# A token embedding, attention and expert-choice kernel: twelve projection buffers, value loads moved to SP's queue, one root per chunk, and another step order on TensorE

## The chip, the cores and the metric

The kernel runs on one core of one Trainium2 chip. The metric is the device time of one launch in microseconds (us), the median of several launches. What the change does is read from one profiled execution, whose span is the time from its first to its last recorded instruction.

## What is computed

4096 tokens (2 x 2048) are embedded by a factored table, pass one attention layer and one expert-choice feed-forward layer. All is float32.

```python
h = einsum('bsr,re->bse', A[x], B)            # A: 50257 x 64, B: 64 x 256
n = layernorm(h)                              # 256 channels, no scale
Q, K, V = (n @ W.T + b  for q, k, v)          # 16 heads of 16
# the einsums sum over d and run the softmax over the 16 heads of the same token:
# every token has its own 16 x 16 score matrix
out = softmax(Q K^T / 4) V ;  h = h + out.reshape(2, 2048, 256) @ Wo.T + bo
# experts: 48 experts, each takes its best 128 tokens of layernorm(h)
vals, idx = top_k((xf @ Wr.T).T, 128);  w = softmax(vals)
y = (gelu(xg @ W1 + b1) @ W2 + b2) * w ;  h = h + scatter_add(idx, y)
```

In the kernel the 4096 tokens are 8 chunks of 512 (CH = 512, NC = 8). Within a chunk the attention is done by small matmuls of 128x32 against 128x64 operands, 64 for the scores and 64 for the values of each half chunk.

## The kernel before

Five engines run one program each, in order, and meet through semaphores. The work has three stages: embedding and attention over the chunks (to about 285 us), output projection, router and the choice of tokens (to about 375 us), and 48 experts (to the end). The change touches the first stage alone, and the few waits with which the next stage begins.

The first stage is a software pipeline over steps c = 0 .. 10 (`embed_chunks`, LAG = 3). In step c there are up to three parts of work: `front` embeds chunk c, `proj` projects chunk c - 1 to q, k and v in six pieces n = 0 .. 5 (`proj_half(n)` on TensorE, `bias_half(n)` on ScalarE), and `attend` does the attention of chunk c - 3. Steps 0 to 2 have no attention, steps 3 to 7 have all three parts ("full steps"), step 8 has projection and attention, steps 9 and 10 attention alone.

A chunk goes this way. POOL gathers its rows of A (L476, four gathers of 128 rows, into eight slots of `rows_sb`). TensorE transposes a pair of them (L603), VectorE copies the result (L1138), TensorE multiplies by B (L611) into `bank[0]`, and ScalarE copies that to `h_sb` (L911, `h_copy`), one buffer for both halves of a chunk. POOL stores it to DRAM (L343); SP does for chunk 0. VectorE takes mean and variance (L1143, L1147), ScalarE the root (L915, `root`), VectorE the reciprocal (L1169) and the scaled rows (L1172, `pair_norm`), TensorE transposes them (L616) and ScalarE copies them (L920, `xT_copy`). All this is done twice per chunk, j = 0 and 1. The projection (L641) is evicted with its bias by ScalarE (L942 for n < 4, L946 for n = 4 and 5) into `qkv_sb`, which has two buffers. A buffer is free when the store of two pieces ago has landed:

```python
if n >= 2:
    sc.wait_ge(s_qkv_st[n - 2], 16 * (c + 1))
else:
    wait_from_first(sc, s_qkv_st[n + 4], 16 * c)
```

POOL issues the store of each piece (L495). In the step after, the chunk is loaded again in the layout of the attention: SP loads keys (L388, eight transfers into `k_bd[cp]`) and queries (L394, eight into `q_op`, of which there is one buffer; the wait for the scores of the chunk before stands ahead of the last key load), ScalarE issues the eight value loads (L998, `load_v`), four after `xT_copy` 0 and four after `xT_copy` 1.

The attention of a half chunk is: scores on TensorE (L659), less the row's maximum on VectorE (L1185, L1188), exponentials on ScalarE (L953), sums, reciprocals and the product on VectorE (L1193, L1195, L1197), transposes (L667), two copies on ScalarE (L962), the value product (L679), a copy on VectorE (L1202), transposes (L688), and a copy to `y_t` on ScalarE (L971).

TensorE's order in a full step is: rows 0, proj 0, embed 0, scores 0, proj 1, scores 1, rows 1, normed rows 0, proj 2, embed 1, prob transpose 0, proj 3, value 0, prob transpose 1, proj 4, value 1, normed rows 1, out transpose 0, proj 5, out transpose 1.

Of the kernel before, what the change touches and what calls it, by code (L numbers as in the profile page):

```python
# [49 lines left out]
def tower_kernel(nc, ids, A, B, WqT, WkT, WvT, WoT, bqkv, bo, WrT, W1, b1T, W2, b2T, out):  # L50
# [27 lines left out]
    with ctx:  # L78
# [29 lines left out]
        rstd = sb("rstd", [P, 2])  # L108
        rows_sb = sb("rows_sb", [P, 2 * TC, RANK])
# [14 lines left out]
        h_sb, at = carve(work, at, 2 * E)  # L124
        h_sb = h_sb.rearrange("p (k e) -> p k e", k=2)
        xa, at = carve(work, at, 2 * RANK)
# [10 lines left out]
        qkv_sb, at = carve(work, at, 2 * CH)  # L137
        qkv_sb = qkv_sb.rearrange("p (k t) -> p k t", k=2)
# [101 lines left out]
        s_h_st0 = sem("s_h_st0")  # L240
        s_h_st = sem("s_h_st")
# [9 lines left out]
        s_qkv_st = [sem(f"s_qkv_st{n}") for n in range(6)]  # L251
# [87 lines left out]
        def store_h(eng, c, j):  # L339

            eng.wait_ge(s_h_sb, 2 * c + j + 1)
            for v in range(2):
                eng.dma_start(h_rows[c, :, 2 * j + v:8:4, :], h_sb[G * v:G * v + G, :, :]).then_inc(  # L343
                    s_h_st0 if c == 0 else s_h_st, 16)

        LAG = 3

        def operand_source(c, w, t):
            return qkv_dram[bass.ds(c, 1), w, :, G * t:G * t + G]
# [19 lines left out]
        def _(sp):  # L369
# [9 lines left out]

            def load_k(c, cp):  # L380


                sp.wait_ge(s_qkv_st[2], 16 * (c + 1))
                sp.wait_ge(s_qkv_st[3], 16 * (c + 1))
# [6 lines left out]
            def load_q(c, cp):  # L391

                for u in range(8):
                    sp.dma_start(q_op[D * u:D * u + D, H * (u // 4):H * (u // 4) + H, :],  # L394
                                 operand_source(c, 0, u).rearrange("c (h d) g -> (c d) h g", d=D)).then_inc(s_qk[cp], 16)
                    if u == 0:
                        wait_from_first(sp, s_pv, 2 * (c - 1))

# [3 lines left out]
            def sp_step(c, cp, front, project, attend):  # L402
# [14 lines left out]
            sp.wait_ge(s_h_st, 32 * (NT // 2 - 2))  # L417
# [44 lines left out]
        def _(pool):  # L462
# [6 lines left out]
            def gather(t):  # L469
# [4 lines left out]
                if t >= 2 * TC:  # L474
                    pool.wait_ge(s_xn, (t - 2 * TC) // 2 + 1)
# [16 lines left out]
            def store_qkv(c, n):  # L492

                pool.wait_ge(s_qkv_sb, 6 * c + n + 1)
                pool.dma_start(qkv_dram[c, n // 2, (n % 2) * P:(n % 2) * P + P, :], qkv_sb[:, n % 2, :]  # L495
                               ).then_inc(s_qkv_st[n], 16)

            def store_and_gather(c, j):

                if 0 < c < NC:  # L500
                    store_h(pool, c, j)
                if c + 2 < NC:
                    for k in range(2):
                        gather((c + 2) * TC + 2 * j + k)
# [10 lines left out]
            for n in (4, 5):  # L515
                pool.wait_ge(s_qkv_st[n], 16 * NC)
            pool.wait_ge(s_h_st, 32 * (NT // 2 - 2))
            pool.wait_ge(s_xT_sb, NT // 2)
# [75 lines left out]
        def _(pe):  # L594
# [18 lines left out]
            def xn_transpose(c, j):  # L613
                pe.wait_ge(s_xn, 2 * c + j + 1)
                wait_from_first(pe, s_xT_sb, 2 * c + j)
                pe.transpose(bank[1][:, 0:P], xa[:, :], ident[:, :]).then_inc(s_xT, 1)  # L616
# [15 lines left out]
            def project(c, cp, n):  # L632

                if n == 0:
                    if c == 0:
                        pe.wait_ge(s_bw_sb, 2)
                    pe.wait_ge(s_xT_sb, 2 * c + 2)
# [65 lines left out]
            def pe_step(c, cp, front, proj, attend):  # L703
# [6 lines left out]
                if front:  # L710
                    rows_transpose(c, cp, 0)
                proj_half(0)
                if front:
                    embed(c, 0)
                if attend:
                    scores(c - LAG, 1 - cp, 0)
                proj_half(1)
# [6 lines left out]
                if front:  # L724
                    rows_transpose(c, cp, 1)
                    xn_transpose(c, 0)
                proj_half(2)
                if front:
                    embed(c, 1)
# [9 lines left out]
                if front:  # L739
                    xn_transpose(c, 1)  # L740
                if attend:
                    out_transpose(c - LAG, 1 - cp, 0)
                proj_half(5)
# [159 lines left out]
        def _(sc):  # L903
            def h_copy(c, j):
                sc.wait_ge(s_h, 2 * c + j + 1)
                wait_from_first(sc, s_xn, 2 * c + j)
                if isinstance(c, int) and c < 2 and 2 * c + j <= 2:
                    wait_from_first(sc, s_h_st0, 32 * (2 * c + j))
                else:
                    sc.wait_ge(s_h_st, 32 * (2 * c + j - 2))  # L910
                sc.activation(h_sb[:, :, :].rearrange("p k e -> p (k e)"), bank[0][:, :], ACT.Identity).then_inc(s_h_sb, 1)  # L911
# [5 lines left out]
            def xT_copy(c, cp, j):  # L917
                sc.wait_ge(s_xT, 2 * c + j + 1)
                wait_from_first(sc, s_qkv, 6 * (c - 1))
                sc.activation(xaT[:, cp, j, :], bank[1][:, 0:P], ACT.Identity).then_inc(s_xT_sb, 1)  # L920
# [9 lines left out]
            def bias_add(c, n):  # L930

                k = n % 2
                sc.wait_ge(s_qkv, 6 * c + n + 1)
                if isinstance(c, int) and c == 0 and n == 0:
                    sc.wait_ge(s_w, 16 * 4)
                if n >= 2:
# [554 lines left out]
```

## Time and profile before

| | |
|---|---|
| median of 3 runs | 671.89 us (670.22 to 672.89) |
| the profiled execution's own time | 671.72 us |
| its span | 669.9 us |
| TensorE busy / VectorE / ScalarE / POOL | 523.8 / 316.5 / 269.7 / 236.7 us |
| mean granted TensorE clock | 0.906 of full speed |

The launch is 1.8 us longer than the span. Busy times are sums over the whole span, over stages that have little to do with each other: what the first stage is bound by has to be read from stretches of it. A granted clock of 1.00 is 2.4 GHz, one of 0.50 is 1.2 GHz; a stretch between them has spent time at both.

### The profile page before, as it was taken

Reading aid. Unit: us, or ns where it says so; the run is one execution under the profiler, and the core shown is the slowest. Engines: PE = TensorE matmul, PEld = TensorE weight load, DVE = VectorE, ACT = ScalarE, POOL = GpSimd, SP = SyncE. Lnnn points to the kernel's source line nnn. Section 1 sums busy time; section 2 is a strip of 40 time slices with the busy share of each in tenths; the row PEclk is TensorE's granted clock in tenths of the full one; section 3 lists DMA queues with packets and bytes.
Section 4 is the critical chain, followed back from the end, with each engine's and each line's share of the span. In section 5 each row is a group of like instructions: output and inputs, shape, how many; then the busy total and the mean of one; then the engine's idle time right before and its main releaser. Section 6 shows DMA issues by size and latency. Waiting matters only on the chain.

```text
span 669.9 us, 14924 instructions
## 1 busy us (share of the span) xinstructions
PE 523.8 (78%) x5314; PEld 428.7 (64%) x5314; DVE 316.5 (47%) x859; ACT 269.7 (40%) x644; POOL 236.7 (35%) x248
## 2 busy tenths in 40 slices
PE   1466768878777778799910179999999999999993
PEld 0222455556545657666500069999999999999992
DVE  6342345362644441767799833333333343434332
ACT  2133365555646543355410024444444444444441
POOL 7555333233111122033400043545444545354422
PEclk9966788989988899999975569999999999999998
DMA  3137587856768664167689727999999999993322
GB/s 104 25 106 190 146 150 124 141 127 128 140 117 138 131 114 86 46 207 227 211 315 387 268 56 216 291 289 287 291 271 300 287 278 286 295 277 62 52 26 23
DMA packets 115826, 120.85 MB, mean 180 GB/s; under 512 B 58688, under 2 KB 79040, under 8 KB 115776
## 3 DMA queue, kind: packets, MB, share of 16 engines
q1 hardware_dynamic: 82944, 86.05, 44.2%
q0 software_dynamic: 15424, 29.90, 19.1%
q10 hardware_dynamic: 17408, 4.20, 4.4%
q8 instruction: 36, 0.59, 0.4%
q14 instruction: 14, 0.11, 0.1%
HBM read 88.66 MB, written 31.46 MB: 179 GB/s over the span
## 4 chain that ended last, share of the span: by engine, by line
PE 65%; DVE 15%; ACT 6%; issue 5%; ACTq 4%; DMA 3%; POOL 1%; POOLq 0%; DVEq 0%
PE att_ps L829 26%; PE att_ps L679 7%; PE proj_ps L842 7%; PE proj_ps L699 5%; PE att_ps L659 4%; ACTq L998 4%; DVE y_t L1303 3%; PE bank L819 3%; PE bank L611 2%; PE att_ps L766 2%; PE proj_ps L641 2%; DMA qkv_dram<-work 2%; ACT prob_t L962 2%; PE proj_ps L850 2%; PE bank L863 1%
## 5 line engine op out<-in xcount | busy, mean ns | idle before, releaser
L829 PE MATMUL att_ps<-work,big 128*128 128x128 f32 x1536 | 189.2, 277 | 0.0
L829 PEld LDWEIGHTS att_ps<-work,big 128*128 128x128 f32 x1536 | 183.0, 194 | 1.4 <-issue 0.2
L1105 ACT ACTIVATE work<-att_ps,y_t 128x128 f32<-128x128 f32 x384 | 109.4, 368 | 150.2 <-PE att_ps L829 150.1
L582 POOL DMA_INDIRECT out<-work,y_t x48 | 75.9, 1582 | 133.8 <-DVE work L1406 43.4
L568 POOL DMA_INDIRECT work<-xn_dram,y_t x48 | 47.5, 989 | 73.2 <-DVE y_t L1364 55.1
L1393 DVE TENSOR_SCALAR work<-proj_ps,y_t 128x128 f32<-128x128 f32 x96 | 29.3, 346 | 91.1 <-PE proj_ps L842 88.9
L679 PE MATMUL att_ps<-big,prob_t 128*32 128x64 f32 x1024 | 55.6, 398 | 15.3 <-ACT prob_t L962 15.3
L495 POOL DMA_DIRECT2D qkv_dram<-work x48 | 28.1, 588 | 107.6 <-ACT work L942 58.2
L679 PEld LDWEIGHTS att_ps<-big,prob_t 128*32 128x32 f32 x1024 | 49.1, 155 | 21.8 <-issue 12.1
L641 PE MATMUL proj_ps<-work 64*128 64x256 f32 x192 | 40.1, 499 | 26.1 <-ACT work L946 19.8
L1143 DVE BATCH_NORM_STATS2 bn<-work 128x6 f32<-128x256 f32 x64 | 28.2, 482 | 58.8 <-ACT work L911 58.3
L1401 DVE TENSOR_SCALAR work<-proj_ps,y_t 128x256 f32<-128x256 f32 x48 | 23.2, 484 | 64.2 <-PE proj_ps L850 45.8
L842 PE MATMUL proj_ps<-work,big 128*64 128x128 f32 x768 | 52.5, 279 | 0.0
L659 PEld LDWEIGHTS att_ps<-big 128*32 128x32 f32 x1024 | 43.2, 179 | 9.1 <-issue 9.1
L659 PE MATMUL att_ps<-big 128*32 128x64 f32 x1024 | 47.8, 371 | 0.0
L942 ACT ACTIVATE work<-proj_ps,bqkv_sb 128x512 f32<-128x512 f32 x32 | 32.6, 1020 | 36.1 <-PE proj_ps L641 18.7
L842 PEld LDWEIGHTS proj_ps<-work,big 128*64 128x64 f32 x768 | 40.9, 136 | 5.8 <-issue 0.2
L476 POOL DMA_INDIRECT rows_sb<-A,ids_sb x32 | 31.6, 989 | 36.2 <-DVE work L1172 29.7
L527 POOL TENSOR_TENSOR work<-work,b_sb 128x512 f32<-128x512 f32 x16 | 22.2, 1392 | 61.3 <-DMA out<-work 27.6
L641 PEld LDWEIGHTS proj_ps<-work 64*128 64x128 f32 x192 | 16.9, 213 | 41.0 <-issue 29.0
L1202 DVE COPY prob_xn<-att_ps 128x512 f32<-128x512 f32 x16 | 11.0, 689 | 39.8 <-PE att_ps L679 39.8
L611 PE MATMUL bank<-b_sb,work 128*128 128x512 f32 x32 | 25.1, 876 | 4.2 <-DVE work L1138 4.2
(155 smaller groups left out, 685.7 us busy)
## 6 DMA issues: line engine op xcount, KB each, us to landing
big<-W SPq DMA_DIRECT2D x48, 1024.0 KB, 6.3
qkv_dram<-work POOLq DMA_DIRECT2D x48, 256.0 KB, 3.1
big<-W SPq DMA_DIRECT2D x48, 256.0 KB, 7.8
big<-qkv_dram SPq DMA_DIRECT2D x128, 64.0 KB
big<-qkv_dram ACTq DMA_DIRECT2D x64, 64.0 KB, 4.0
work<-h_dram SPq DMA_DIRECT2D x16, 256.0 KB, 3.0
out<-work SPq DMA_DIRECT2D x16, 256.0 KB, 3.0
xn_dram<-work SPq DMA_DIRECT2D x16, 256.0 KB, 2.2
```

The lines of the kernel that those rows point to most:

```text
L476: pool.indirect_dma_start(out=rows_sb[:, k, :], out_offset=None, in_=A, in_offset=bass.IndirectOffsetOnAxis(ap=ids_sb[:, col:col + 1], axis=0)
L568: pool.indirect_dma_start(out=xg[:, e % 4, :], out_offset=None, in_=xn_dram, in_offset=bass.IndirectOffsetOnAxis(ap=tok_idx[:, e:e + 1], a ...
L582: pool.indirect_dma_start(out=out, out_offset=bass.IndirectOffsetOnAxis(ap=rows, axis=0), in_=y_sb[:, e % 4, :], in_offset=None, compute_o ...
L611: pe.matmul(bank[0][:, :], rowsT[:, :], b_sb[:, :], start=True, stop=True).then_inc(s_h, 1)
L641: last = pe.matmul(proj_ps[:, k, 0:E], bw_sb[r, n * P:(n + 1) * P], xaT[r, cp, :, :].rearrange("p j t -> p (j t)"), start=True, stop=True)
L659: last = pe.matmul(att_ps[32 * q:32 * q + 32, 2 * cp + half, at:at + 4 * H], q_op[:, :, g], k_bd[cp][:, :, g], start=True, stop=True)
L679: last = pe.matmul(att_ps[32 * q:32 * q + 32, 2 * cp + half, at:at + 4 * D], prob_t[:, half, be, 2 * q + a, :, :].rearrange("p b h -> p (b ...
L699: last = pe.matmul(bank[2 + k][:, n * E:(n + 1) * E], att_sb[k][:, h, n, :], wo_sb[:, h, :], start=(h == 0), stop=(h == NH2 - 1))
L829: last = pe.matmul(h_bank[2 * k + half][:, q * P:(q + 1) * P], w1[:, h, ss, mh * P:(mh + 1) * P], xgT[:, k, h * P:(h + 1) * P], start=(h = ...
L842: last = pe.matmul(bank[2 + k][KO * v:KO * v + KO, h * P:(h + 1) * P], w2[:, ss, mh, :], act[:, k, MH * ss + mh, :], start=(mh == 0), stop ...
L942: sc.activation(to.rearrange("p (a t) -> p a t", a=2), proj_ps[:, :, 0:E], ACT.Identity, bias=bqkv_sb[:, n:n + 1]).then_inc(s_qkv_sb, 1)
L1105: last = sc.activation(act[:, k, n, :], h_bank[2 * k + half][:, q * P:(q + 1) * P], ACT.Gelu, bias=b1_sb[:, bass.ds(e * SUB * MH + n, 1)])
```

## The change

- `qkv_sb` has twelve buffers, one for each of the six pieces of two chunks, in a part of `big` that this stage leaves unused. ScalarE's wait is then for a store of two chunks ago. The stores' semaphores are split by chunk parity.
- `load_v` goes from ScalarE to SP, behind `load_k` and `load_q`.
- The normalisation of a chunk is done once, not twice: one root (L915) of 128x4, one reciprocal and one product on VectorE (`scale_rows` in place of `pair_norm`), two transposes in a row (`row_transpose`) and one copy of 128x256 (`xT_copy`). The product is a tensor_tensor with a broadcast factor where it was two tensor_scalar.
- `h_sb` has two buffers, one for each half, with semaphores of their own. The embedding's copy no longer waits for the store of the half before nor for its normalisation.
- The step orders of TensorE, ScalarE and VectorE are other ones. TensorE: rows 0, scores 0, embed 0, proj 0, rows 1, scores 1, embed 1, proj 1, proj 2, prob transpose 0, proj 3, value 0, prob transpose 1, proj 4, value 1, out transpose 0, row transpose, proj 5, out transpose 1.
- POOL does the four gathers of chunk c + 1 at the start of step c; before, it did those of chunk c + 2 in step c, two after each of two stores.
- In step 1 the four memsets of `v_bd[1]` on VectorE stand together behind the first row copy; before, two stood behind each `pair_norm`.

The diff, cut to its core:

```diff
-        h_sb, at = carve(work, at, 2 * E)
-        xa, at = carve(work, at, 2 * RANK)
+        h_sb, at = carve(work, at, 4 * E)
+        xa, at = carve(work, at, 4 * RANK)
-        qkv_sb, at = carve(work, at, 2 * CH)
+        qkv_sb = big[:, 4 * KV + 2 * H * G:4 * KV + 2 * H * G + 12 * CH].rearrange("p (k t) -> p k t", k=12)
...
@@ sync
             def load_q(c, cp):
+                sp.wait_ge(s_qkv_st[cp][0], 16 * (c // 2 + 1))
+                sp.wait_ge(s_qkv_st[cp][1], 16 * (c // 2 + 1))
...
+            def load_v(c, cp):
+                sp.wait_ge(s_qkv_st[cp][4], 16 * (c // 2 + 1))
+                sp.wait_ge(s_qkv_st[cp][5], 16 * (c // 2 + 1))
+                for n in range(8):
+                    w, u = n // 4, n % 4
+                    sp.dma_start(v_bd[cp][H * n:H * n + H, D * u:D * u + D, :],
+                                 operand_source(c, 2, 2 * u + w)...).then_inc(s_v[cp], 16)
...
                     load_k(c - 2, cp)
                     load_q(c - 2, cp)
+                    load_v(c - 2, cp)
...
@@ gpsimd
                 if t >= 2 * TC:
-                    pool.wait_ge(s_xn, (t - 2 * TC) // 2 + 1)
+                    pool.wait_ge(s_xn, t // TC - 1)
...
-            for c in range(NC + 1):
+            for c in range(1, NC + 1):
+                if c + 1 < NC:
+                    for t in range(TC):
+                        gather((c + 1) * TC + t)
                 for n in range(6):
-                    if c > 0:
-                        store_qkv(c - 1, n)
-                    if n in (0, 2):
-                        store_and_gather(c, n // 2)
+                    store_qkv(c - 1, n)
+                    if c < NC and n in (0, 2):
+                        store_h(pool, c, n // 2)
...
@@ tensor
+            def row_transpose(c):
+                pe.wait_ge(s_xn, c + 1)
+                wait_from_first(pe, s_xT_sb, c)
+                for j in range(2):
+                    last = pe.transpose(bank[1][:, j * P:(j + 1) * P],
+                                        xa[:, 2 * j:2 * j + 2, :].rearrange("p k r -> p (k r)"), ident[:, :])
+                last.then_inc(s_xT, 1)
...
@@ scalar
             def h_copy(c, j):
                 sc.wait_ge(s_h, 2 * c + j + 1)
-                wait_from_first(sc, s_xn, 2 * c + j)
...
+                wait_from_first(sc, s_bn, 4 * (c - 1) + 2 * j + 2)
...
-            def root(c, j):
-                sc.wait_ge(s_mv, 4 * c + 2 * j + 2)
-                sc.activation(std[:, j, :], mean_var[:, j, :, 1], ACT.Sqrt, bias=eps[:, :]).then_inc(s_std, 1)
+            def root(c):
+                sc.wait_ge(s_mv, 4 * c + 4)
+                sc.activation(std[:, :, :], mean_var[:, :, :, 1], ACT.Sqrt, bias=eps[:, :]).then_inc(s_std, 1)
...
@@ bias_add
-                if n >= 2:
-                    sc.wait_ge(s_qkv_st[n - 2], 16 * (c + 1))
-                else:
-                    wait_from_first(sc, s_qkv_st[n + 4], 16 * c)
-                to = qkv_sb[:, k, :]
+                if c >= 2:
+                    sc.wait_ge(s_qkv_st[c % 2][n], 16 * (c // 2))
+                to = qkv_sb[:, 6 * (c % 2) + n, :]
...
@@ vector
+            def scale_rows(c, cp):
+                wait_from_first(dve, s_xT, c)
+                dve.wait_ge(s_std, c + 1)
+                dve.reciprocal(row_rstd[:, :], std[:, :, :].rearrange("p j k -> p (j k)")).then_inc(s_rstd, 1)
+                dve.wait_ge(s_rstd, c + 1)
+                dve.tensor_tensor(xa[:, :, :], rows_sb[:, cp * TC:cp * TC + TC, :],
+                                  row_rstd[:, :].unsqueeze(2).to_broadcast([P, TC, RANK]), ALU.mult).then_inc(s_xn, 1)
```

The new orders of a step are, with the parts that a step has: ScalarE: h_copy 0, bias 0, exponentials 0, h_copy 1, bias 1, bias 2, exponentials 1, copies of prob 0, bias 3, copies of prob 1, root, bias 4, y_out 0, xT_copy, bias 5, y_out 1. VectorE: rows copy 0, less_max 0, stats 0, rows copy 1, less_max 1, sums 0, stats 1, sums 1, attended 0, scale_rows, attended 1.

## Rows read from the trace of the kernel before

**Rows 1.** The page, busy time over the span: engine, us, share, instructions.
```profile
PE 523.8 (78%) x5314; PEld 428.7 (64%) x5314; DVE 316.5 (47%) x859; ACT 269.7 (40%) x644; POOL 236.7 (35%) x248
```

**Rows 2.** Windows by step: length, each engine's busy us, clock, DMA share, GB/s.
```profile
52.72:72.07 19.35, 11.39 (x33) 4.30 (x33) 3.65 (x18) 6.32 (x14) 9.78 (x14) 0.59 0.76 198
72.07:101.23 29.16, 22.89 (x305) 16.16 (x305) 12.91 (x30) 15.80 (x24) 10.15 (x14) 0.85 0.71 139
...
160.58:188.98 28.40, 22.17 (x306) 16.23 (x305) 14.01 (x30) 16.84 (x25) 6.14 (x10) 1.00 0.78 137
...
218.45:240.61 22.16, 18.17 (x297) 14.52 (x298) 7.73 (x12) 12.18 (x17) 2.77 (x5) 0.92 0.71 139
```

**Rows 3.** Waits from 30 to 260 us: who, on whom, total us, times, longest.
```profile
PE proj_ps L641 <- ACT work L946: 19.8, 9, 3.0
...
ACT work L946 <- DMA qkv_dram<-work: 6.4, 2, 3.5
```

**Rows 4.** Chain that ended last, step 6: start us, us, what.
```profile
160.58 1.05 PE bank L611 x2
161.64 2.97 PE att_ps L659 x52
...
170.74 0.63 ACTq L998
...
174.71 3.42 DVE prob_xn L1197
...
180.11 3.46 PE att_ps L679 x51
...
188.28 0.70 PE proj_ps L641 x4
```

**Rows 5.** Timeline of ScalarE and VectorE, step 6: start, us, instruction.
```profile
171.47 0.69 ACT L942 ACTIVATE work<-proj_ps,bqkv_sb 128x512 f32<-128x512 f32 x1 [2.06 <-issue]
...
172.06 0.59 ACT L911 ACTIVATE work<-bank 128x512 f32<-128x512 f32 x1
...
172.54 0.63 ACT L953 ACTIVATE prob_xn<-prob_xn 128x512 f32<-128x512 f32 x1
...
173.06 1.18 ACT L962 ACTIVATE prob_t<-att_ps 64x512 f32<-64x512 f32 x2
```

**Rows 6.** Chain that ended last, step 8, second scores to first probability transpose.
```profile
222.01 3.01 PE att_ps L659 x53
...
228.22 0.68 PE att_ps L667 x4
```

**Rows 7.** Timeline of the first 30 us: start, us, engine, instruction.
```profile
14.21 0.45 PE L603 MATMUL bank<-ident,rows_sb 128*128 128x128 f32 x1 [0.78 <-ACT work L911]
...
15.91 5.61 DVE L1172 TENSOR_SCALAR work<-rows_sb,rstd 128x64 f32<-128x64 f32 x2
...
17.81 3.62 POOL L490 MEMSET big<- 128x1024 f32 x4
...
27.98 4.80 PE L628 MATMUL att_ps<-work 128*128 128x256 f32 x12 [0.47 <-ACT work L924]
```

**Rows 8.** Timeline of step 1.
```profile
38.43 0.91 DVE L1223 MEMSET big<- 128x1024 f32 x1 [0.16 <-issue]
...
40.62 2.08 PE L611 MATMUL bank<-b_sb,work 128*128 128x512 f32 x2 [0.93 <-DVE work L1138]
...
45.35 1.23 PE L641 MATMUL proj_ps<-work 64*128 64x256 f32 x4 [1.51 <-ACT work L942]
```

**Rows 9.** Timeline of step 6: the second scores, then SP's query loads.
```profile
165.18 3.02 PE L659 MATMUL att_ps<-big 128*32 128x64 f32 x64
...
168.62 4.49 SPq L394 DMA_DIRECT2D big<-qkv_dram  x8
```

**Rows 10.** DMA issues by line: KB each, median us from issue to landing.
```profile
big<-qkv_dram ACTq DMA_DIRECT2D x64, 64.0 KB, 4.0
```

**Rows 11.** The page, costliest groups: xcount | busy us, mean ns | idle before, releaser.
```profile
L476 POOL DMA_INDIRECT rows_sb<-A,ids_sb x32 | 31.6, 989 | 36.2 <-DVE work L1172 29.7
```

More of the change, by code:

```diff
@@ L239, in tower_kernel @@
         s_h_sb = sem("s_h_sb")
-        s_h_st0 = sem("s_h_st0")
-        s_h_st = sem("s_h_st")
+        s_h_st0 = [sem(f"s_h_st0{j}") for j in range(2)]
+        s_h_st = [sem(f"s_h_st{j}") for j in range(2)]
         s_bn = sem("s_bn")
@@ L250, in tower_kernel @@
         s_qkv_sb = sem("s_qkv_sb")
-        s_qkv_st = [sem(f"s_qkv_st{n}") for n in range(6)]
+        s_qkv_st = [[sem(f"s_qkv_st{n}_{k}") for n in range(6)] for k in range(2)]
         s_qk = [sem(f"s_qk{k}") for k in range(2)]
@@ L611, in embed @@
                 pe.matmul(bank[0][:, :], rowsT[:, :], b_sb[:, :], start=True, stop=True).then_inc(s_h, 1)
[L613 to L616, printed above, removed]
+            def row_transpose(c):
+                pe.wait_ge(s_xn, c + 1)
+                wait_from_first(pe, s_xT_sb, c)
+                for j in range(2):
+                    last = pe.transpose(bank[1][:, j * P:(j + 1) * P],
+                                        xa[:, 2 * j:2 * j + 2, :].rearrange("p k r -> p (k r)"), ident[:, :])
+                last.then_inc(s_xT, 1)
             def factor_times_weights():
@@ L711, in pe_step @@
                     rows_transpose(c, cp, 0)
+                if attend:
+                    scores(c - LAG, 1 - cp, 0)
+                if front:
+                    embed(c, 0)
                 proj_half(0)
                 if front:
[L714 to L717, printed above, removed]
+                    rows_transpose(c, cp, 1)
                 if attend:
@@ L1011, in act_step @@
                 if is_last(c):
-                    for n in (4, 5):
-                        sc.wait_ge(s_qkv_st[n], 16 * NC)
-                    sc.wait_ge(s_rowsT, NT // 2)
+                    for k in range(2):
+                        for n in (4, 5):
+                            sc.wait_ge(s_qkv_st[k][n], 16 * (NC // 2))
+                    sc.wait_ge(s_xn, NC)
                     lay_pair(0, 0)
@@ L1027, in act_step @@
                 if front:
-                    xT_copy(c, cp, 0)
-                if 0 <= c - 2 < NC:
-                    load_v(c - 2, cp, 0)
+                    h_copy(c, 1)
+                bias_half(1)
                 bias_half(2)
-                if front:
-                    h_copy(c, 1)
                 if attend:
@@ L1036, in act_step @@
                     prob_t_copy(c - LAG, 1 - cp, 0)
-                if front:
-                    root(c, 1)
                 bias_half(3)
@@ L1041, in act_step @@
                     prob_t_copy(c - LAG, 1 - cp, 1)
+                if front:
+                    root(c)
                 if is_last(c):
@@ L1219, in dve_step @@
             def dve_step(c, cp, front, proj, attend):
-                def zero_v(part):
-                    if isinstance(c, int) and c == 1:
-                        dve.memset(v_bd[1][:, part * 16:part * 16 + 16, :], 0.0).then_inc(s_zero1, 1)
                 if front:
                     rowsT_copy(c, 0)
-                    pair_stats(c, 0)
-                    pair_norm(c, 0)
-                zero_v(0)
-                zero_v(1)
+                if c == 1:
+                    for part in range(4):
+                        dve.memset(v_bd[1][:, part * 16:part * 16 + 16, :], 0.0).then_inc(s_zero1, 1)
                 if attend:
```

117 lines of the change are left out of this document (42 added, 75 removed).

## The prediction, made before the change was run

> **What bounds the kernel now.** I read the page first: TensorE is busy for 78% of the span, ScalarE for 40% [rows 1], but that is a mean over three stages, and the change touches only the first. So I cut the first stage into its steps, from the end of one step's first projection piece to the next one's [rows 2]. The five full steps (3 to 7) run from 72.07 to 218.45 us, 146.4 us in all or 29.3 us each, and TensorE works 22 to 24 us of each, at a granted clock of 0.85 to 1.00. The DMA engines are 0.71 to 0.78 busy. No engine is full: a full step is a chain of hand-overs, and TensorE stands idle for 6 to 7 us of it. The waits say on whom: nine times TensorE's projection waited for ScalarE's L946, 19.8 us together, and L946 itself waited twice, 6.4 us together, for a store to land [rows 3]. The chain of step 6 says why L946 is late: ScalarE's queue issues value loads (L998) at 0.63 us each (one row of eight [rows 4]). They come in two trains of four, 2.5 us each. The first stands between xT_copy 0 and bias 2, so exponentials 1 and the copies of prob are behind it. The second stands ahead of y_out 0 and bias 5, and the next step's first projection starts only behind bias 5. In that chain the step passes through both trains.
>
> **The new full step, put on a clock.** I set up one full step in TensorE's new order, time 0 at its row transpose. Durations are of steps 6 and 8: scores 3.0, embed 1.05, a projection piece 0.70, value product 3.46 [rows 4], four transposes 0.68 [rows 6], one transpose about 0.3 (a quarter of that and the drain), bias 0.69, h_copy 0.59, exponentials 0.63, the pair of prob copies 1.18 [rows 5]; a hand-over between engines costs about 0.1.
> Rows 0, scores 0, embed 0, proj 0: to 5.2. Rows 1 waits for h_copy 0 in the same bank (4.6 to 5.2) and ends at 5.6; scores 1 ends at 8.65, call it S. Meanwhile VectorE has done less_max 0, stats 0 and rows copy 1 in the three us of scores 1, and ScalarE bias 0 and exponentials 0, its table load included.
> Behind S: embed 1 to 9.9, proj 1 to 10.6, bias 1 to 11.35, proj 2 (which waits for it) to 12.2. VectorE needs 3.2 us from the end of the second scores to the first probability transpose (222.01 + 3.01 to 228.22) [rows 6], so this is ready at 11.85 and runs behind proj 2, to 12.9. Bias 2 ends at 12.95, exponentials 1 at 13.6, the prob copies at 14.9. Value 0 ends at 18.4, transpose 1 at 19.1, its copies at 20.3, value 1 at 23.85. Then out transpose 0, row transpose (two), proj 5 and out transpose 1, 0.6 to 0.7 each: 26.5. Proj 3 and 4 lie in the gaps ahead of the value products.
> Forecast 26.5 against 29.3 us: 2.8 less, five times, 14.0 us at these digits, 13.9 from 146.4 - 132.5. Below, the step cannot be less than TensorE's own work, 22.2 to 23.7 us in these steps [rows 2]; above, a hidden hand-over or two would give 28.
>
> **What lies beside the path.** Root (its table load is the one that root 1 had), reciprocal and scale_rows fall into value 1. In step 6 a VectorE product over SBUF that began in a value product lasted 3.42 us, to that product's end (L1197 at 174.71; value 0 ended at 178.1) [rows 4]. I take the same for scale_rows: it ends with value 1 at 23.9, out transpose 0 runs until 24.5, so the row transpose is not late; attended 1, queued behind it on VectorE, ends at 24.8, and out transpose 1 needs it at 25.8. Cost nothing, with 1 us to spare; without that cover up to 1 us a step. ScalarE's root ahead of bias 4 costs 1.6 us with the table load in a stretch of 3.5: nothing. One root, one reciprocal and one copy fewer save busy time off the path: nothing. The twelve buffers remove the store waits; in full steps that is already counted in the 2.8, as the new clock has no wait for a store.
> POOL: four gathers stand ahead of the stores, 0.99 us each [rows 11] and about 0.3 between them, and wait for scale_rows of the step before. They run from the last 2 us of a step to about 4 us into the next; the first store behind them is due at 6. Nothing.
> SP now issues 24 loads a step. From S: the last key load, eight queries, eight values, 17 at about 0.6 (8 in 4.49 [rows 9]), to S + 10; then seven keys once the store of piece 3 has landed, about S + 14 to S + 19, and the next S is at S + 26.5. It has 7 us to spare. It loads queries before values, so the queries go out as early as before.
>
> **Start.** Before, VectorE's L1172 began at 15.91 and lasted 5.61 us, beside POOL's memsets, which ended at 21.43; the second embedding stood behind it [rows 7]. In the new order rows copy 1 is no longer behind a product, only behind stats 0: embed 1 runs from 15.6 to 17.7 (2.08 at the low clock [rows 8]), h_copy, stats and root end at 19.9. For scale_rows beside the memsets there is no row; the nearest, L1172, would hold it until 21.5, undisturbed it ends at 20.6. I take 21.5. Two transposes, the factor's own transposes and their copy, 2.0, put the factor matmuls (L628, 4.80 [rows 7]) at 23.5 to 28.3, against 32.8: 4.5 us less, 5.4 at the other end, 3 if stats too are slowed.
> The Trainium skill, page "SBUF — State Buffer", section "SBUF: two separate sides", says that VectorE and GpSimd lock a shared port pair, and that a VectorE instruction with two SBUF inputs is shut out only by a GpSimd instruction that reads SBUF. A memset reads nothing; by that rule the product ends at 20.6 and the sum would be 0.9 lower. The row of L1172 agrees with the lock, no row shows the exception.
>
> **Steps 1 and 2.** From the factor's end to the start of the scores of step 3. Before: 32.8 to 72.07, 39.3 us. New, at the low clock (0.59 in step 2 [rows 2]; projection 1.23, embed 2.08 [rows 8]). Step 1: embed 0 and proj 0 to 2.5; the four memsets of 0.91 [rows 8] hold VectorE until 5.0 and with it stats 0 and rows copy 1, so embed 1 ends at 8.5; then five projections that alternate with their bias, about 1.95 each, to 18.2. That step loses about 2 us by the memsets' new place and gains the waits for stores. Step 2: embed 0 19.1 to 21.2, proj 0, rows 1, stats, embed 1 to 25.5, and again five pieces to 35.1. 39.3 - 35.1 = 4.2 us less; bounds 1 (memsets slowed by POOL, a hand-over more) to 8 (below).
>
> **Step 8 and on.** Before 22.16 from behind the first projection; new 22.9 with it, as neither train nor store is on its path: 0.7 more. Steps 9 and 10 keep their order. SP's loads for the next stage go out 5 us later, behind the last values, and their sum is wanted only in step 10, some 9 us later: nothing.
>
> **Sum.** 13.9 + 4.5 + 4.2 - 0.7 = 21.9 us. The profiled execution took 671.7, span 669.9; the median is 671.9, the same within 0.2. 671.9 - 21.9 = 650.0 us.
>
> **Rivals.**
> *A new wait in the full step* (0.15). The section from S to value 0 has four hand-overs between TensorE and ScalarE in a row (bias 1, bias 2, exponentials 1, copies), with 0.1 to spare. If h_copy 1 or a bias, which writes SBUF beside TensorE's reads, takes longer, value 0 moves. 1.5 us a step: 28.0, 657.5 us.
> *TensorE's clock rises in the early steps* (0.13). Granted 0.59 in step 2, with TensorE busy for 11.4 of 19.4 us [rows 2]; the new step does the same work in 17. At the high clock a projection is 0.53 shorter and an embedding 1.0, for 10 of the 12 and 3 of the 4 on the path about 8 us less: 642. The Trainium skill, "TensorE: Matmul & The Clock Gate", "Part 1: The HAM clock gate", says that activity releases the throttle; by it a denser step is a likelier one to run at the high level. Against it: 0.59 to 0.68 busy is still thin.
> *Queries late, slower than before* (0.04). `q_op` has one buffer. Its loads go out when scores 1 of a step is done, and scores 0 of the next step wants them. The change pushes scores 1 back in the step and pulls scores 0 forward: the window was from 168.2 [rows 9] to behind the embedding that starts step 7 (188.98 + 2.08 at the low clock [rows 4, 8]), about 22.8 us; it becomes 26.5 - 8.65 = 17.85. The step is 8.65 + the landing time if that is longer. At 20.6 us the gain of the full steps is gone; it decides at 22.2, where five steps are 1.6 us longer each and eat the 8 us of the other parts; at 25, 33.65 a step, the kernel takes 650 + 5 x 7.15 = 686. The last query is issued 5 us behind S, value loads landed in a median 4.0 [rows 10]: about 10 us. I see no reason for double that, even at a DMA share of 0.71 x 29.3 / 26.5 = 0.79.
> *No change* (0.03): the trains gone, VectorE or DMA bound at once at 29 us a step, and the start's gain lost to the memsets: 669.
> *TensorE packed fully* (0.05): 25 us a step, 642.5.
>
> **Numbers.** My forecast has 0.60: 643 to 656 around 650. The range 641 to 660 takes in the new wait, the clock and the packed step, and leaves out 0.07 for the two rivals above it and some for the ends. 0.5% (3.4 us) is about what a measurement can tell here. Faster by more than that 0.93, within it 0.03, slower 0.04.
>
> **What would show it.** Right: no L998 on ScalarE's queue; no wait of ScalarE for a store; steps of 26 to 27 us between the first row transposes; TensorE's projection no longer waiting for L946; L628 near 23.5. Wrong: scores 0 waiting for a load into `big`; value 0 later than S + 6.5; L1138 of step 1 behind 6 us of memsets; a clock under 0.9 in full steps.

## The result: 5.3% faster, more than forecast

| | before | after |
|---|---|---|
| median | 671.93 us (4 runs) | 636.16 us (634.96 to 637.61, 4 runs) |
| span of the profiled execution | 669.9 us | 633.3 us |

The ratio is 0.9471, 95% interval 0.944 to 0.9503: 35.8 us less, where 21.9 were forecast and the range ended at 641. The direction was right, the size was not. (The profiled execution took 635.14 us, 1.0 less than the median, so its misses below add up to 14.8 us and not to 13.8.)

The page of the kernel after, engine shares, the slices and the clock (columns as in [rows 1]):

```profile
PE 518.2 (82%) x5314; PEld 426.4 (67%) x5314; DVE 309.4 (49%) x827; ACT 274.5 (43%) x628; POOL 235.6 (37%) x248
...
PE   2578898898898688998000799999999999999993
...
PEclk9965999999998899999655699999999999999997
```

TensorE's total busy time fell by only 5.6 us (523.8 to 518.2), so most of the gain is idle time. The change touches the first stage, the left half of the slices. To place it, I cut the first stage where the forecast had cut it. Windows of the kernel after: end of the factor matmuls to the start of step 3, the five full steps one by one, step 8 (columns as in [rows 2]):

```profile
26.52:58.92 32.40, 22.60 (x64) 8.34 (x63) 9.63 (x32) 12.18 (x24) 14.87 (x23) 0.64 0.59 167
58.92:83.97 25.05, 22.29 (x307) 16.33 (x305) 13.46 (x26) 15.94 (x22) 9.82 (x14) 0.92 0.73 178
83.97:107.91 23.94, 21.24 (x306) 15.52 (x305) 12.85 (x26) 16.67 (x24) 9.88 (x14) 1.00 0.59 160
107.91:133.05 25.14, 22.45 (x306) 16.52 (x305) 15.48 (x26) 18.63 (x24) 9.70 (x14) 1.00 0.57 152
133.05:157.41 24.36, 21.66 (x306) 15.85 (x305) 14.13 (x26) 17.69 (x24) 10.61 (x14) 1.00 0.57 156
157.41:181.90 24.49, 21.80 (x307) 15.82 (x305) 13.70 (x26) 17.50 (x24) 5.95 (x10) 1.00 0.59 159
181.90:203.91 22.01, 18.91 (x298) 14.69 (x297) 8.01 (x12) 15.18 (x18) 3.23 (x6) 0.92 0.51 142
```

| stretch, us | before | forecast | after | miss |
|---|---|---|---|---|
| start to end of factor matmuls | 32.8 | 28.3 | 26.5 | 1.8 |
| to the start of step 3 | 39.3 | 35.1 | 32.4 | 2.7 |
| five full steps | 146.4 | 132.5 | 123.0 | 9.5 |
| step 8 | 22.2 | 22.9 | 22.0 | 0.9 |
| step 9 to the end | 429.3 | 429.3 | 429.4 | -0.1 |
| span | 669.9 | 648.1 | 633.3 | 14.8 |

(The marks between the stretches are the end of a step's first projection before, and its first row transpose in the forecast and after, so the misses compare like with like.) A full step is 24.6 us, not 26.5, down from 29.3. One window over all five shows of what kind the gain is. Kernel before, then kernel after:

```profile
72.07:218.45 146.38, 114.35 (x1523) 81.32 (x1525) 68.22 (x149) 82.71 (x120) 41.90 (x62) 0.90 0.70 132
```

```profile
58.92:181.90 122.98, 109.44 (x1523) 80.04 (x1521) 69.62 (x130) 86.42 (x110) 45.96 (x66) 0.98 0.61 161
```

The same 1523 matmuls. TensorE's idle time fell from 32.0 to 13.5 us (18.5 us), and its busy time from 114.4 to 109.4 (4.9 us), because the granted clock rose from 0.90 to 0.98. Before, TensorE stood idle for 2.7 us ahead of the first projection of a step, and the embedding behind that wait took 2.00 us in the chain of steps 4 and 7, where it takes 1.05 at the full clock:

```profile
101.23 2.00 PE bank L611 x2
...
188.98 2.00 PE bank L611 x2
```

It was not so behind every such wait: the first embeddings of steps 5 and 6 took 1.55 and 1.12. TensorE's own work, which the forecast took as the floor of a step (22.2 to 23.7 us), fell with it to between 21.2 and 22.5.

The waits of the kernel after, 58 to 183 us, show what is left on TensorE (columns as in [rows 3]):

```profile
PE att_ps L693 <- ACT prob_t L971: 8.2, 10, 1.0
...
PE proj_ps L655 <- ACT big L951: 3.9, 5, 0.8
```

Before each value product it waits 0.65 to 1.0 us for the prob copies, and once a step 0.8 us for bias 1. From these steps the waits of [rows 3], for L946 and for stores to land, are gone.

### The profile page after: what moved, and what is told of

Its sections match the earlier page's. It is cut to its first block, busy times and chain, and to the rows that moved or that the text cites. A ratio compares the mean times of both kernels' runs of the same rounds, so it can differ in the third digit from the quotient of the medians.

```text
span 633.3 us, 14853 instructions
## 1 busy us (share of the span) xinstructions
PE 518.2 (82%) x5314; PEld 426.4 (67%) x5314; DVE 309.4 (49%) x827; ACT 274.5 (43%) x628; POOL 235.6 (37%) x248
## 4 chain that ended last, share of the span: by engine, by line
PE 76%; DVE 12%; ACT 5%; issue 4%; DMA 1%; POOLq 0%; POOL 0%; DVEq 0%; ACTq 0%
PE att_ps L842 27%; PE att_ps L693 9%; PE proj_ps L855 7%; PE att_ps L673 7%; PE proj_ps L713 5%; PE proj_ps L655 4%; DVE y_t L1280 3%; PE bank L622 3%; PE bank L832 3%; ACT prob_t L971 2%; PE att_ps L779 2%; PE proj_ps L863 2%; PE bank L876 2%; ACT big L951 1%; PE att_ps L702 1%
## 5 line engine op out<-in xcount | busy, mean ns | idle before, releaser
L1093 ACT ACTIVATE work<-att_ps,y_t 128x128 f32<-128x128 f32 x384 | 109.4, 368 | 149.8 <-PE att_ps L842 149.8
L1370 DVE TENSOR_SCALAR work<-proj_ps,y_t 128x128 f32<-128x128 f32 x96 | 29.3, 347 | 92.5 <-PE proj_ps L855 92.5
L511 POOL DMA_DIRECT2D qkv_dram<-big x48 | 26.9, 560 | 108.8 <-ACT big L951 54.9
L693 PE MATMUL att_ps<-big,prob_t 128*32 128x64 f32 x1024 | 53.8, 386 | 14.8 <-ACT prob_t L971 14.8
L693 PEld LDWEIGHTS att_ps<-big,prob_t 128*32 128x32 f32 x1024 | 47.7, 148 | 20.8 <-issue 11.2
L655 PE MATMUL proj_ps<-work 64*128 64x256 f32 x192 | 38.6, 483 | 10.4 <-ACT big L951 9.4
L538 POOL TENSOR_TENSOR work<-work,b_sb 128x512 f32<-128x512 f32 x16 | 21.4, 1341 | 62.2 <-DMA out<-work 27.7
L951 ACT ACTIVATE big<-proj_ps,bqkv_sb 128x512 f32<-128x512 f32 x32 | 36.5, 1139 | 12.3 <-PE proj_ps L655 11.6
L1131 DVE BATCH_NORM_STATS2 bn<-work 128x6 f32<-128x256 f32 x64 | 27.1, 464 | 16.1 <-ACT work L924 15.6
L622 PE MATMUL bank<-b_sb,work 128*128 128x512 f32 x32 | 23.0, 808 | 7.5 <-DVE work L1126 7.5
L1169 DVE TENSOR_REDUCE row_max<-att_ps 128x32 f32<-128x512 f32 x16 | 11.3, 703 | 36.5 <-PE att_ps L673 36.5
```

Source lines behind the costliest of these rows:

```text
L622: pe.matmul(bank[0][:, :], rowsT[:, :], b_sb[:, :], start=True, stop=True).then_inc(s_h, 1)
L655: last = pe.matmul(proj_ps[:, k, 0:E], bw_sb[r, n * P:(n + 1) * P], xaT[r, cp, :, :].rearrange("p j t -> p (j t)"), start=True, stop=True)
L693: last = pe.matmul(att_ps[32 * q:32 * q + 32, 2 * cp + half, at:at + 4 * D], prob_t[:, half, be, 2 * q + a, :, :].rearrange("p b h -> p (b ...
L951: sc.activation(to.rearrange("p (a t) -> p a t", a=2), proj_ps[:, :, 0:E], ACT.Identity, bias=bqkv_sb[:, n:n + 1]).then_inc(s_qkv_sb, 1)
L1093: last = sc.activation(act[:, k, n, :], h_bank[2 * k + half][:, q * P:(q + 1) * P], ACT.Gelu, bias=b1_sb[:, bass.ds(e * SUB * MH + n, 1)])
```

## The experiments

Twelve kernels ran, each timed against the kernel before on the same chip. Theory T at the outset: the two trains of value loads on ScalarE set the full step of the kernel before. Rival O: the step orders do, and single parts only shift the wait. "Full step" below is a fifth of the time from the first scores of step 3 to the first scores of step 8, 28.9 us before and 24.5 after. (In the order of before, an embedding of 2.0 us stands between the first projection and the scores of step 3, and none does in step 8, so this measure gives that order 0.4 us a step too little beside the new one. By the marks of the table it is 29.3 before and 24.6 after.)

The kernel after was timed in another comparison than these twelve, which ran in three. The kernel before had a median of 671.9 us in its comparison, and of 672.8, 670.2 and 671.2 in theirs. A difference between an experiment's median and that of the kernel after can therefore be off by 1 to 2 us; the starts of the scores, read from the traces, are given beside it.

**The value loads alone.** `load_v` of the kernel before goes to SP:

```diff
-                if 0 <= c - 2 < NC:
-                    load_v(c - 2, cp, 0)          # ScalarE, and the same for train 1
...
@@ sync, sp_step
                     load_q(c - 2, cp)
+                    load_v(c - 2, cp)
```

> The kernel before with one edit: the value loads go to SP's queue. Theory T (the two trains of value loads on ScalarE set the full step): TensorE's wait ahead of the first projection, 2.7 us a step, goes, and value 0 starts 0.5 us earlier; about 3 us in each of five steps and a little in steps 2 and 8, 654 to 658 us. Rival O (the step order sets it, and without the trains the same hand-overs only end elsewhere): under 5 us, 667 or more.

Measured 651.98 us, ratio 0.9691 (0.9655 to 0.9727): 20.8 us from this one edit, more than theory T asked for; full step 25.4. Rival O falls. Made alone, in the old order, this edit gives more than half of the 35.8 us; undone in the new order it is worth less (below).

**The buffers alone.** The kernel before with the twelve buffers; of the edit, the wait is shown:

```diff
-                if n >= 2:
-                    sc.wait_ge(s_qkv_st[n - 2], 16 * (c + 1))
-                else:
-                    wait_from_first(sc, s_qkv_st[n + 4], 16 * c)
-                to = qkv_sb[:, k, :]
+                if c >= 2:
+                    sc.wait_ge(s_qkv_st[c % 2][n], 16 * (c // 2))
+                to = qkv_sb[:, 6 * (c % 2) + n, :]
```

> The kernel before with one edit: twelve projection buffers. The waits of ScalarE for stores to land were 6.4 + 3.0 us in three places, 11.4 us of the chain. Theory T: about that comes off, 6 to 9 us, 663 to 666 us. Rival O: the waits pass on to the value trains behind them, under 3 us, 669 or more.

667.44 us, ratio 0.9922 (0.9896 to 0.9947): 5.4 us, short of theory T's 6 to 9 and above rival O's 3. 3.4 of it lie ahead of step 3 (its first scores start at 70.6 in place of 74.0), and 0.5 a full step.

**Both.** The kernel before with the two edits above.

> The kernel before with both edits, twelve buffers and value loads on SP; orders, roots and h_sb as before. Theory T: 20 to 24 us, 648 to 652 us, so that the new orders, the one root and the second h_sb hold the other 12 to 16. Rival O: no more than 10 us, 662 or more, and the orders hold 25.

650.05 us, ratio 0.9664 (0.9629 to 0.9699), 22.8 us; full step 25.2. Theory T's numbers hold, though the two gains overlap (20.8 + 5.4). What is left between this and the kernel after, 14 us, is the orders and the single normalisation. The first scores of step 3 start at 69.5 here and at 59.3 there, so 10 of the 14 us come before the first attention, some 3 of them only because the scores now stand ahead of a projection and an embedding of their own step. By the marks of the table a full step is 25.6 here and 24.6 there, so about 5 us lie in the five full steps. No run has the single normalisation or the second `h_sb` alone; the runs on the memsets and on TensorE's order below cover the rest only in part.

**One train at a time.** The kernel before with only the second train on SP (`for n in range(4, 8)`), then with only the first (`for n in range(0, 4)`).

> The kernel before with the second train of four value loads (behind xT_copy 1, ahead of y_out 0 and bias 5) moved to SP; the first stays on ScalarE. Both trains moved gave 20.8 us, 3.5 us in each full step. Theory T2 (the second train is the dear one: TensorE's first projection waits 2.7 us a step for bias 5 behind it): 2.5 to 2.8 us a step, 656 to 659 us. Rival F (the first train is, since exponentials 1 and the prob copies stand behind it): 1 us a step or less, 664 or more.

654.58 us, ratio 0.9769 (0.9726 to 0.9812): 16.6 us, and 3.2 in a full step (25.7), somewhat more than theory T2's 2.5 to 2.8.

> The kernel before with the first train of value loads (behind xT_copy 0, ahead of bias 2) moved to SP; the second stays on ScalarE. Theory T2: 0.5 to 1 us a step, 665 to 669 us. Rival F: 2.5 us a step, 657 or less. If the two single gains add up to less than 20.8, each train hid part of the other.

666.44 us, ratio 0.9929 (0.9906 to 0.9953). The second train is worth 16.6 us, the first 4.7 (0.7 in a full step), together 21.3 against 20.8: theory T2 holds in kind, and neither hides the other. TensorE's wait shows it. The waits from 74 to 200 us, first with the second train gone, then with it kept:

```profile
PE proj_ps L652 <- ACT work L957: 2.5, 4, 1.0
```

```profile
PE proj_ps L652 <- ACT work L957: 11.1, 4, 2.9
```

The second train stands between `xT_copy` and bias 5, and the next step's first projection is ahead of everything on TensorE. It cost 2.7 us of waiting and, behind that, the lower clock. Full steps with the second train kept had a granted clock of 0.93, with both gone 0.98.

**The loads back on ScalarE in the new order.** The kernel after, with four loads behind bias 1 and four behind bias 4:

```diff
                 bias_half(1)
+                if 0 <= c - 2 < NC:
+                    load_v(c - 2, cp, 0)
                 bias_half(2)
...
                 bias_half(4)
+                if 0 <= c - 2 < NC:
+                    load_v(c - 2, cp, 1)
                 y_half(0)
```

> The kernel after with one part undone: the value loads are issued by ScalarE again, four behind bias 1 and four behind bias 4. Theory T: bias 2 and what follows it to value 0 come 2.5 us later, y_out 0 and bias 5 too; 2.5 to 3.5 us a step, 650 to 656 us. Rival O: in the new order the trains fall into stretches in which ScalarE has time, under 5 us, 641 or less.

645.30 us, ratio 0.9603 (0.957 to 0.9635): 9.1 us slower than the kernel after, between the two expectations; the scores of step 9 come 9.8 us later; full step 26.0, 1.5 more. Its timeline shows why. The first train stands between bias 1 and bias 2 (96.90 + 2.58), which TensorE waits for; the second falls into value 1 (107.32 to 110.7), where ScalarE has time. By this trace the new order takes the sting out of the second train, and only out of it; no run in the new order has one train alone.

```profile
96.90 2.58 ACTq L996 DMA_DIRECT2D big<-qkv_dram  x4
99.59 0.69 ACT L940 ACTIVATE big<-proj_ps,bqkv_sb 128x512 f32<-128x512 f32 x1 [2.08 <-issue]
...
107.32 3.36 PE L682 MATMUL att_ps<-big,prob_t 128*32 128x64 f32 x64 [0.65 <-ACT prob_t L960]
107.32 1.29 ACTq L996 DMA_DIRECT2D big<-qkv_dram  x2
```

**Two buffers in the new order.**

```diff
-                if c >= 2:
-                    sc.wait_ge(s_qkv_st[c % 2][n], 16 * (c // 2))
-                to = qkv_sb[:, 6 * (c % 2) + n, :]
+                if n >= 2:
+                    sc.wait_ge(s_qkv_st[c % 2][n - 2], 16 * (c // 2 + 1))
+                elif c >= 1:
+                    sc.wait_ge(s_qkv_st[(c - 1) % 2][n + 4], 16 * ((c - 1) // 2 + 1))
+                to = qkv_sb[:, n % 2, :]
```

> The kernel after with its projection output in two buffers again, and the waits that go with them: piece n waits for the store of piece n - 2. A store lands about 3.0 us behind its issue. Theory T (in the full steps the stores have time, only the dense steps 1 and 2 want the buffers): full steps within 0.3 us of 24.5, 4 to 6 us in steps 1 and 2, 640 to 643 us. Rival O (the denser order needs them everywhere): 0.8 us or more in each full step as well, 646 or more.

641.39 us, ratio 0.9575 (0.9543 to 0.9606): 5.2 us slower; the first scores start 3.1 us later (4 to 6 were expected), those of step 9 4.6 us, and a full step takes 24.6. Theory T. The buffers are mostly for the dense steps without attention.

**Scores first, undone.**

```diff
+                proj_half(0)
+                if front:
+                    embed(c, 0)
                 if attend:
                     scores(c - LAG, 1 - cp, 0)
-                if front:
-                    embed(c, 0)
-                proj_half(0)
```

> The kernel after with one part of TensorE's order undone: proj 0 and embed 0 ahead of scores 0, as before, nothing else. Theory T: proj 0 waits for bias 5, which ends 1.0 to 1.5 us behind out transpose 1, and the wait stands ahead of everything; about 1 us in five steps, 640 to 642 us. Rival O (what counts is the stretch behind the second scores, whose order is kept): under 0.3 us a step, 637.5 or less.

644.99 us, ratio 0.9612 (0.9578 to 0.9647): 8.8 us slower, more than theory T asked for. By the marks of the table a full step takes 25.7 us against 24.6, 1.1 more, which is theory T's figure. The scores of step 9 come 9.1 us later than in the kernel after, so the full steps hold 5 to 6 of it. Another 1.6 are lost in steps 1 and 2, for which theory T had nothing: the first row transpose of step 3 starts at 60.5 against 58.9. Up to there TensorE waits 1.6 us for h_copy 0 ahead of rows 1, which follows embed 0 at once in this order, 0.9 us for L942 and 0.6 us more for the last biases, and 1.5 us less for L1126.

**The product's kind.** `scale_rows` as four tensor_scalar:

```diff
-                dve.tensor_tensor(xa[:, :, :], rows_sb[:, cp * TC:cp * TC + TC, :],
-                                  row_rstd[:, :].unsqueeze(2).to_broadcast([P, TC, RANK]), ALU.mult).then_inc(s_xn, 1)
+                for n in range(TC):
+                    last = dve.tensor_scalar(xa[:, n, :], rows_sb[:, cp * TC + n, :], row_rstd[:, n:n + 1], None, ALU.mult)
+                last.then_inc(s_xn, 1)
```

> The kernel after with scale_rows as four tensor_scalar instructions in place of one tensor_tensor with a broadcast. Theory T (a tensor_scalar over SBUF is shut out by POOL's memsets, as L1172 was in the kernel before, and the tensor_tensor is not): in step 0 the product ends at 21.3 or later in place of 20.3, the factor matmuls start 1.0 to 1.4 us later, the full steps stay; 637 to 638 us. Rival O (L1172 was stretched by something else): 20.3 again and 636.

640.20 us, ratio 0.9555 (0.9525 to 0.9585), more than the 1 to 2 us expected. Step 0 is as theory T has it. First the kernel after, then the tensor_scalar; POOL's memsets ran beside both, to 21.3 and 21.4:

```profile
17.67 3.62 POOL L506 MEMSET big<- 128x1024 f32 x4
...
19.85 0.42 DVE L1157 TENSOR_TENSOR work<-rows_sb,row_rstd 128x256 f32<-128x256 f32 x1
```

```profile
17.82 3.62 POOL L506 MEMSET big<- 128x1024 f32 x4
...
20.01 1.71 DVE L1158 TENSOR_SCALAR work<-rows_sb,row_rstd 128x64 f32<-128x64 f32 x4
```

One runs at its own pace, the other ends only behind the memsets: one of its four instructions lasted 1.49 us. Four undisturbed ones take 0.74 us (step 1 of the same trace) where the tensor_tensor takes 0.42, so 0.3 us of the difference is their number and 1.0 the memsets. The factor matmuls start 1.45 us later (23.37 against 21.92). By the scores of step 9 the difference is 1.95 us; the other 2 us lie in the stages behind, which are the same code, and stay unexplained.

**POOL's memsets out of step 0.** b_both, with the memsets of `prob_t` and `k_bd[1]` behind POOL's first gathers for chunk 2:

> The kernel before with twelve buffers and value loads on SP (b_both, 650.1 us), and POOL's memsets of prob_t and k_bd[1] moved behind its first gathers for chunk 2, out of the time of step 0's normalisation. Theory M (step 0's 6 us are VectorE shut out by those memsets): L1172 takes 0.4 in place of 5.6 us, the factor matmuls start at 23 in place of 28.0, 645 us. Rival O (they come from the new order of step 0, which puts embed 1 ahead of the normalisation): under 2 us, 648 or more.

644.70 us, ratio 0.9611 (0.9567 to 0.9655): 5.4 us less than b_both, and the first scores start 5.1 us earlier (64.4 against 69.5). L1172 (L1167 here) takes 0.42 and the factor matmuls start at 22.78, against 28.0:

```profile
15.76 0.42 DVE L1167 TENSOR_SCALAR work<-rows_sb,rstd 128x64 f32<-128x64 f32 x2
...
22.78 5.16 PE L642 MATMUL att_ps<-work 128*128 128x256 f32 x12 [0.47 <-ACT work L938]
```

Theory M. The old order with another place for the memsets starts within 0.9 us of the new order (21.92). In step 0 the new kernel gained by getting out of the memsets' way.

**The memsets of v_bd[1].** The kernel after, two of the four behind stats 1 and two behind scale_rows:

> The kernel after with the four memsets of v_bd[1] in step 1 moved on VectorE: two behind stats 1, two behind scale_rows, in stretches in which it was idle for 3.5 and 3.0 us. Theory T: embed 1 of step 1 starts at 29.2 in place of 32.4, its rows copy no longer being behind them; 3.2 us less, 632 to 634 us. Rival O (that step's time is handed back later, by the queries' and keys' loads or by the scores' start): under 1 us, 635.5 or more.

633.31 us, ratio 0.9445 (0.9398 to 0.9493). The first scores start at 54.7 in place of 59.3, 4.6 us earlier. The ratio's interval overlaps that of the kernel after, so the total alone would not show it; the start of the scores does. Of the 4.6 us, 1.3 are handed back by the scores of step 9, which start 3.3 us earlier (200.6 against 203.9). Embed 1 of step 1 starts 1.6 us earlier (30.78 against 32.37), half of what was expected, since the factor matmuls took 5.30 us in that run against 4.60. Much of the rest came with the clock, which was 0.75 from 27.1 to the first scores, against 0.64 from 26.5 on in the kernel after.

**The best version.** a_memset, and the second prob copy of each chunk shared between two engines:

```diff
-                for b in range(2):
+                for b in range(2 - half):            # ScalarE: for half 1 only partitions 0 to 63
...
+            def low_copy(c, cp):                    # VectorE, behind attended 0
+                dve.wait_ge(s_pt, 2 * c + 2)
+                dve.tensor_copy(prob_t[64:P, 1, :, :, 1, :]..., att_ps[64:P, 2 * cp + 1, :]...).then_inc(s_pt_low, 1)
```

> The kernel after with the memsets of v_bd[1] moved (a_memset) and the second prob copy of each chunk split: partitions 0 to 63 on ScalarE, 64 to 127 on VectorE at the same time. ScalarE's pair took 1.19 us ahead of value 1, of which TensorE's proj 4 covers 0.6. If that hand-over sets the step, value 1 starts 0.55 us earlier in eight chunks, 4 us less than a_memset: 628 to 630 us. If VectorE's copy is slow beside ScalarE's or attended 0 stands ahead of it too long, no change from a_memset, 633.

628.92 us (628.08 to 631.43), ratio 0.9385 (0.9339 to 0.9431), the median that was expected, but not for the reason given. The two copies run side by side, and value 1 starts at 122.79, 0.15 us behind the later one:

```profile
121.77 0.59 ACT L974 ACTIVATE prob_t<-att_ps 64x512 f32<-64x512 f32 x1 [1.52 <-PE att_ps L682]
121.95 0.69 DVE L1190 COPY prob_t<-att_ps 64x512 f32<-64x512 f32 x1
```

From the start of prob transpose 1 (121.08) to value 1 it is 1.71 us, where the kernel after has 1.95: 0.24 less where 0.55 was expected, since VectorE's copy takes 0.69 and starts 0.2 later, behind attended 0. The full step is 24.35 us against a_memset's 24.7, and the scores of step 9 come 1.9 us earlier. The rest of the 4.4 us between the two medians, which are from different chips, no row accounts for, and the intervals of the two ratios overlap: that the median fell on the forecast is luck in part. Against the kernel before it is 6.2% faster, 628.9 against 671.2 us in the same comparison.

## Why the prediction was wrong

**What bounds the kernel: right.** It named the two trains, the waits ahead of the first projection and the stores. The single-train runs bear that out: 16.6 us for the train ahead of bias 5, 4.7 for the other.

**The new full step, put on a clock: this step failed.** It gave 26.5 us, and 24.6 were measured; 9.5 of the 14.8 us are here. The order of events was right, and so was each wait (bias 1 ahead of proj 2, copies ahead of both value products). What was mis-sized are the groups that follow each other on one engine, on TensorE above all. I laid each group's listed time end to end, and added about 0.1 behind each. But a listed time runs to the modelled end of the last matmul, and the next group starts before it. TensorE of the kernel after, end of step 4 (start, length):

```profile
105.98 0.66 PE L702 MATMUL att_ps<-ident,prob_xn 128*128 128x128 f32 x4
106.48 0.38 PE L628 MATMUL bank<-ident,work 128*128 128x128 f32 x2
106.79 0.70 PE L655 MATMUL proj_ps<-work 64*128 64x256 f32 x4
107.42 0.66 PE L702 MATMUL att_ps<-ident,prob_xn 128*128 128x128 f32 x4
107.91 0.27 PE L614 MATMUL bank<-ident,rows_sb 128*128 128x128 f32 x1
```

From start to start the four groups take 0.50, 0.31, 0.63 and 0.49, 1.93 us together; I had counted 2.65. In the same step, with the forecast's figure behind each: S at 8.3 (8.65), from S to value 0 5.65 (6.3), value 0 3.0 (3.45), value 0's end to value 1 1.95 (1.95), value 1 3.1 (3.5), tail 1.9 (2.65). The rows for it were in the trace of before: in the same place groups followed each other by their own matmuls' pace.

ScalarE's instructions follow each other in the same way. Ahead of value 0 stand bias 2, exponentials 1 and the copies of prob, here in step 5:

```profile
119.44 0.69 ACT L951 ACTIVATE big<-proj_ps,bqkv_sb 128x512 f32<-128x512 f32 x1 [0.80 <-PE proj_ps L655]
120.03 0.62 ACT L962 ACTIVATE prob_xn<-prob_xn 128x512 f32<-128x512 f32 x1
120.55 1.18 ACT L971 ACTIVATE prob_t<-att_ps 64x512 f32<-64x512 f32 x2
```

From start to start the first two take 1.11 us, and are listed with 1.31; this is 0.2 of the 0.65 us that the section from S to value 0 was shorter. [rows 5] shows the same of before: L942, L911, L953 and L962 start 0.59, 0.48 and 0.52 us apart and are listed with 0.69, 0.59 and 0.63.

Over the five steps the miss of 1.9 us is, in the mean, 0.2 up to S, 0.6 from S to value 0, 0.3 in the two value products together and 0.7 in the tail. The value products are listed with 3.1 to 3.75, 3.4 in the mean, against my 3.46, so step 4 is the short end. Of the two steps of over 25 us, step 5 (107.91 on) has the long products, 3.68 and 3.75. The other, step 3, lost its time at its start instead: S came at 8.9, with a granted clock of 0.92 in the step.

**Start: the wrong end was taken.** I took the product to be held by POOL's memsets until 21.5; it ran in 0.42 us and ended at 20.3, 1.2 of the 1.8 us. The other 0.6 are the way from it to the factor matmuls (1.65 against 2.0) and the factor matmuls themselves (4.60 against 4.80). The sentence drawn from the Trainium skill ("SBUF — State Buffer", section "SBUF: two separate sides") had the right answer: a_ts shows the tensor_scalar shut out and the kernel after the tensor_tensor with two SBUF inputs not.

**Steps 1 and 2: 2.7 us off.** The four memsets held embed 1 of step 1 about as forecast: it started 5.85 us behind the factor matmuls (6.45 forecast). Their new place was priced at about 2 us against the old one, which no run undoes; against a better place it cost 4.6 us at the first scores. Part of the rival of the clock came true. In the middle of step 1 projections and bias adds alternated every 1.49 us at the high clock, where 1.95 was counted; step 2 ran at the low one. How the 2.7 us divide was not worked out further.

**Step 8** was 0.9 us shorter than forecast. Its forecast was added up in the same way, so the same error is the likely cause; this was not taken apart. **What lies beside the path** held: no wait for a load or for POOL on the path, and scale_rows, stretched to 0.6 to 1.7 us, cost nothing.

**The rivals.** The queries were not late: their last load was issued some 4.5 us behind the second scores (96.7 against 92.3 in step 4). A new wait in the step did not come, and with the real figures the chain from S to value 0 was 0.65 shorter, not longer. The rival "packed fully", 25 us a step and 642.5 in all, was in fact the nearest in kind, at a chance of 0.05 (the rival of the clock, 642, was as near in time, but by steps 1 and 2 alone), and with the start, the early steps and step 8 also better the time fell out of the range. All four terms erred the same way. For the full steps the habit of adding listed times is shown, for step 8 it is likely, and of the start's 1.8 us 1.2 were another error. The range was put together as if the terms could offset each other.

## What to carry to other kernels

DMA issues cost ScalarE 0.6 us each here, and what they cost the kernel is set by the first hand-over queued behind them: the same four issues were worth 16.6 us ahead of bias 5 and 4.7 ahead of bias 2. Put a new schedule on a clock by the time from one group's start to the next one's start in the trace, not by listed lengths end to end, and calibrate it on a step of the old kernel first. Errors of one habit add up, so a range has to move all terms together.

## What the runs showed of the hardware that was not expected

The DMA engines did the same transfers in less of their time when one queue issued all loads. Busy share times length of the five full steps: 102 us before (0.70 x 146.4) and 104 with twelve buffers (0.72 x 143.8), against 73 in b_vsp (0.57 x 128.8) and 75 in the kernel after (0.61 x 123.0); with the loads back on ScalarE 89 (0.68 x 130.4). From issue to landing a 64 KB load took a median of 3.8 to 4.0 us with the loads on two queues, and 3.1 on one. The single-train kernels lie between: 93 us with only the first train on ScalarE (0.71 x 130.4) and 87 with only the second (0.61 x 142.7). So each train adds to it. The landing times do not follow so simply: with the first train on ScalarE they were 4.6 us on SP's queue and 5.0 on ScalarE's, the longest of all, with the second 3.0 and 3.9. No run separates whether it is the second queue itself or what the other queue loads at the same time that costs it.

Instructions of ScalarE and VectorE that write SBUF are stretched while a value product runs, and not always to its end: in the full steps L951 takes 0.69 us alone and 1.88 to 3.69 beside value 0, L1181 0.69 and 1.87 to 3.65. Beside the scores L951 takes 1.10 to 1.17. No experiment took this apart.
